# A feature-interaction tower on eight cores: layer 1 from eight x tiles and two copies of layer 0's output, and a first step cut in two

**Profiler page.** The page is one execution under the profiler, slowest core; times in us unless marked ns, Lnnn a source line. Parts: engine busy times, 40 slices in busy tenths (PEclk is TensorE's granted clock), DMA queues, the critical chain, the costliest instruction groups (busy, mean ns, idle before and its releaser), DMA issues.

```text
span 331.5 us, 3406 instructions; the slowest of 8 cores (324.8 to 331.5 us)
## 1 busy us (share of the span) xinstructions
PE 307.6 (93%) x912; PEld 171.1 (52%) x912; DVE 271.6 (82%) x240; ACT 191.4 (58%) x692; POOL 112.9 (34%) x104
## 2 busy tenths in 40 slices
PE   1893994899999999999999999999999999999997
PEld 0361433456555555556555645564556555555574
DVE  1343457799999989998999899999999899988840
ACT  1120311235896569666867687748684778478532
POOL 3781580024832583148423852286100000000000
PEclk9998797999999999999999999999999999999997
DMA  6557799959946894479565975598369800500000
GB/s 169 155 119 150 167 188 196 217 149 209 210 108 163 174 232 119 129 158 206 114 173 136 200 140 160 129 196 154 109 152 204 169 15 22 169 0 0 3 0 0
DMA packets 18245, 45.26 MB, mean 137 GB/s; under 512 B 4001, under 2 KB 10034, under 8 KB 16178
## 3 DMA queue, kind: packets, MB, share of 16 engines
q1 hardware_dynamic: 12450, 29.68, 39.7%
q0 software_dynamic: 4400, 12.06, 17.5%
q10 hardware_dynamic: 1376, 3.30, 3.8%
HBM read 29.31 MB, written 3.15 MB: 98 GB/s over the span
## 4 chain that ended last, share of the span: by engine, by line
PE 78%; DMA 3%; DVE 2%; ACT 2%; issue 1%; SPq 0%; DVEq 0%; ACTq 0%
PE Z_even L740 29%; PE Z_odd L740 27%; PE Z L740 15%; DMA hs<-hs 3%; PE G L752 2%; PE Z_odd L793 2%; PE S L760 1%; DVE low L639 1%; ACT r L514 1%; PE Z L720 1%; PE Z L766 1%; PE Z_even L766 1%; DVE raw L631 1%; ACT high L466 1%; DVE plain L631 0%
## 5 line engine op out<-in xcount | busy, mean ns | idle before, releaser
L466 ACT ACTIVATE high<-raw 128x1024 fp32r<-128x1024 f32 (+1 forms) x64 | 63.6, 1001 | 89.9 <-DVE raw L631 89.6
L422 POOL DMA_INDIRECT gath<-table,rows_sb x64 | 93.7, 1463 | 17.3 <-issue 17.0
L631 DVE TENSOR_TENSOR plain<-xs,hs 128x1024 f32<-128x1024 f32 (+1 forms) x56 | 85.3, 1523 | 0.2
L631 DVE TENSOR_TENSOR raw<-xs,hs 128x1024 f32<-128x1024 f32 x56 | 67.5, 1218 | 6.2 <-DMA hs<-hs 6.0
L639 DVE TENSOR_TENSOR low<-raw,high 128x1024 fp32r<-128x1024 f32 x56 | 68.4, 1222 | 3.7 <-ACT high L466 3.6
L740 PE MATMUL Z_odd<-plain,w_sb 128*128 128x512 f32 x144 | 66.1, 595 | 0.0
L740 PE MATMUL Z_even<-plain,w_sb 128*128 128x512 f32 x144 | 65.9, 595 | 0.0
L740 PE MATMUL Z<-plain,w_sb 128*128 128x512 f32 x128 | 60.2, 614 | 6.0 <-DVE plain L631 6.0
L503 ACT ACTIVATE direct<-direct 128x32 f32<-128x32 f32 x224 | 47.6, 214 | 0.2
L631 DVE TENSOR_TENSOR plain<-xs,y 128x2048 f32<-128x2048 f32 (+1 forms) x18 | 36.8, 2049 | 9.8 <-DMA xs<-fields_scratch 6.4
L740 PEld LDWEIGHTS Z<-plain,w_sb 128*128 128x128 f32 x128 | 25.0, 197 | 32.9 <-issue 24.9
(11 more groups left out here) (75 smaller groups left out, 265.6 us busy)
## 6 DMA issues: line engine op xcount, KB each, us to landing
hs<-hs SPq DMA_DIRECT2D x24, 448.0 KB
xs<-fields_scratch SPq DMA_DIRECT2D x15, 512.0 KB, 10.6
xs<-fields_scratch POOLq DMA_DIRECT2D x14, 512.0 KB, 7.3
fields_scratch<-gath SPq DMA_DIRECT2D x24, 128.0 KB, 2.2
xf<-fields_scratch SPq DMA_DIRECT2D x8, 256.0 KB, 5.5
y<-fields_scratch SPq DMA_DIRECT2D x14, 128.0 KB, 2.7
y<-fields_scratch POOLq DMA_DIRECT2D x14, 128.0 KB, 3.6
xf<-fields_scratch POOLq DMA_DIRECT2D x7, 256.0 KB, 5.3
```

The costliest lines, as they stand in the source:

```text
L422: nc.gpsimd.indirect_dma_start(gath[:, slot, g * D:(g + 1) * D], None, table, bass.IndirectOffsetOnAxis(rows_sb[:, at:at + 1], 0)).then_in ...
L466: nc.scalar.activation(to, src, ACT.Copy).then_inc(high_done, 1)
L631: nc.vector.tensor_tensor(to, in0, in1, ALU.mult).then_inc(done[KIND[q]], 1)
```

**Timings so far.**

| | before |
|---|---|
| time, median of 3 runs | 332.71 us (331.98 to 369.0) |
| time of the profiled execution | 333.29 us |
| its span, slowest of 8 cores | 331.5 us |
| TensorE busy | 307.6 us (93%) |
| VectorE busy | 271.6 us (82%) |
| ScalarE busy | 191.4 us (58%) |
| GpSimd busy | 112.9 us (34%) |
| data moved by DMA | 45.26 MB, mean 137 GB/s |
| SyncE's DMA queue (q1) | 29.68 MB |
| GpSimd's DMA queue (q0) | 12.06 MB |
| share of the chain that ended last: TensorE / DMA | 78% / 3% |

**Task.**

```python
e = jnp.stack([tbl_0[ids[:, 0]], ..., tbl_31[ids[:, 31]]], axis=1)      # (2048, 32 fields, 32)
def _cin(x, Ws, bs):                                                    # W0 128x(32*32), W1 128x(64*32), W2 1x(64*32)
    h = x
    directs = []
    for i, (W, b) in enumerate(zip(Ws, bs)):
        z = jnp.einsum('bhd,bmd,ohm->bod', h, x, W.reshape(O, H, F))
        z = jax.nn.relu(z + b[None, :, None])
        if i < n_layers - 1:
            h, direct = (z[:, :half, :], z[:, half:, :])
        else:
            direct = z
        directs.append(direct)
    return jnp.sum(jnp.concatenate(directs, axis=1), axis=-1)
h = jnp.concatenate([_cin(e, ...), dense_ctx], axis=1)                  # 128 + 1 + 16 columns
h = jnp.maximum(h @ W_top1 + b_top1, 0.0)                               # 512
h = jnp.maximum(h @ W_top2 + b_top2, 0.0)                               # 256
y = h @ W_top3
```

**Modification.**

- Steps: two of 16 rows, then seven of 32 rows. A short step is 512 columns wide and has its own order of layer 1's units.
- Layer 1's 16 tiles are eight x tiles times two copies of layer 0's output: the output itself and one turned by 32 partitions. Tiles 4 to 7 of x ("far") have a buffer of their own, `xh`.
- A partition holds field p // 4 of group p % 4, so that each load from scratch fills all 128 partitions; all of them, and the stores, go out on SyncE's queue. GpSimd's queue keeps the gathers.
- In the first step y and all four near x tiles are picked by TensorE; the selection matrices are built on the chip from a small ring of ones. Its folded tile is a plain f32 one of 64 partitions.
- Layer 2 reads the gathered rows where they lie, in one of three buffers, and no quarters (`xq`) are loaded.

```diff
+SHORT = ROWS // 2
 G_ROWS = ROWS // J
 W = ROWS * D
 HW, QW = W // 2, W // 4
-NX, NH, TURN = 4, 4, 4
+BANK = 512
+NX, NEAR, NH, TURN = 8, 4, 2, 32
 PLAIN, CUT = 0, 1
 
-OFF = (0, 0, F // 2, F // 2)
+OFF = (0, F // 4, F // 2, 3 * F // 4)
 FAR = (3, 7, 11, 15)
 FOLD = 2
-N0, N1 = NX + 1, NX * NH
+N0, N1 = NEAR + 1, NX * NH
 
 
 L0_UNITS = ((0, 2, PLAIN), (FOLD, 1, CUT), (3, 2, PLAIN))
-L0_FIRST = ((0, 1, PLAIN), (1, 1, PLAIN), (3, 1, PLAIN), (4, 1, PLAIN), (FOLD, 1, CUT))
+L0_FIRST = ((0, 1, PLAIN), (1, 1, PLAIN), (3, 1, PLAIN), (4, 1, PLAIN), (FOLD, 1, PLAIN))
+L1_SHORT = ((0, 1, PLAIN), (1, 1, PLAIN), (2, 2, PLAIN), (4, 2, CUT), (6, 2, PLAIN), (14, 2, CUT),
+            (12, 2, PLAIN), (8, 2, PLAIN), (10, 2, PLAIN))
 L1_UNITS = ((0, 1, PLAIN), (1, 1, CUT), (2, 1, PLAIN), (3, 1, PLAIN),
-            (4, 1, CUT), (5, 1, PLAIN), (6, 2, PLAIN),
-            (8, 1, CUT), (9, 1, CUT), (10, 1, PLAIN), (11, 1, CUT),
+            (8, 1, CUT), (9, 1, PLAIN), (10, 2, PLAIN),
+            (4, 1, CUT), (5, 1, CUT), (6, 1, PLAIN), (7, 1, CUT),
...
             (12, 2, PLAIN), (14, 1, CUT), (15, 1, CUT))
...
-    b, r = divmod(p, F)
+    r, b = divmod(p, J)
...
+def rows_of_steps(batch):
+
+    return [SHORT] * 2 + [ROWS] * (batch // ROWS - 1)
+
+
+def units_of(layer, s, rows):
+    if layer:
+        units = L1_UNITS if rows[s] == ROWS else L1_SHORT
+    else:
+        units = L0_UNITS if s else L0_FIRST
     return [(layer, s, *unit) for unit in units]
 
 
-def order(steps):
-
-    inside = 8
-    seq = units_of(0, 0)
-    for s in range(steps):
-        layer1 = units_of(1, s)
+def order(rows):
+
+    seq = units_of(0, 0, rows)
+    for s in range(len(rows)):
+        layer1 = units_of(1, s, rows)
+        inside = 8 if rows[s] == ROWS else 6
         seq += layer1[:inside]
-        if s + 1 < steps:
-            seq += units_of(0, s + 1)
+        if s + 1 < len(rows):
+            seq += units_of(0, s + 1, rows)
         seq += layer1[inside:]
...
-N_SELECT = 3
-WARM_UP, KEEP_WARM = 6, 4
+N_SELECT = NEAR + 1
+N_RING = 2 * P + 32
+WARM_UP, KEEP_WARM = 3, 2
...
-        gath = sb("gath", [P, 2, G_ROWS * D])
-        xs = sb("xs", [P, 2, NX, W])
+        ids_sb = sb("ids_sb", [P, 1 + GATHERS], i32)
+        rows_sb = sb("rows_sb", [P, GATHERS], i32)
+        gath = sb("gath", [P, 3, G_ROWS * D])
+        xs = sb("xs", [P, 2, NEAR * W])
+        xh = sb("xh", [P, NEAR * W])
         y = sb("y", [P, 2, W])
         xf = sb("xf", [P, 2, 2, HW])
-        xq = sb("xq", [P, 2, QW])
         hs = sb("hs", [P, 2, NH, W])
...
+        def x_tiles(s, i, n):
+
+            near, w = i < NEAR, WIDE[s]
+            if near:
+                return xs[:, s % 2, i * w:(i + n) * w]
+            at = (i - NEAR) * w + (s % 2 * NEAR * w if R[s] == SHORT else 0)
+            return xh[:, at:at + n * w]
+
+        def fields_at(s, row, dims, column=0):
+
+            flat = scratch[s % 2, 0:1, 0:1]
+            return bass.AP(flat.tensor, flat.offset + row * WIDE[s] + column, [[stride, n] for stride, n in dims])
+
+        def selection(i):
+
+            first, step = (J * FAR[0], J * (OFF[1] + FAR[1] - FAR[0])) if i is None else (J * i, J * OFF[1])
+            return bass.AP(ring_sb.tensor, ring_sb.offset + first, [ring_sb.ap[0], [1, J], [J, F], [step, J]])
+
+        def copies(s):
+
+            return 3 if s else 2
...
             def store_fields(s):
-                slot, nth = s % 2, s // 2
-                sp.wait_ge(gathered[slot], 16 * G_ROWS * (nth + 1))
-                if nth:
-
+                slot = s % 2
+                sp.wait_ge(gathered[s % 3], 16 * sum(GROUPS[s % 3:s + 1:3]))
+                if s >= 2:
                     if s > 2:
                         wait_y(sp, s - 2)
-                        wait_x_pair(sp, s - 2, 0)
-                    wait_fold(sp, s - 2)
-                    sp.wait_ge(xq_in[slot], 16 * nth)
-                    wait_x_pair(sp, s - 2, 1)
-                for c in range(3):
-                    sp.dma_start(scratch[slot, c * F:(c + 1) * F, :].rearrange("f (j k) -> (f j) k", j=J),
-                                 gath[:, slot, :]).then_inc(scratch_in[slot], 16)
-                sp.wait_ge(scratch_in[slot], 48 * (nth + 1))
+                        wait_fold(sp, s - 2)
+                    for pair in range(0 if s > 2 else NEAR // 2, NX // 2):
+                        wait_x_pair(sp, s - 2, pair)
+                qw = WIDE[s] // J
+                for c in range(copies(s)):
+                    sp.dma_start(fields_at(s, c * F, [(qw, P), (1, qw)]), gath[:, s % 3, 0:qw])\
+                        .then_inc(scratch_in[slot], 16)
+                sp.wait_ge(scratch_in[slot], stored_copies(s))
 
 
             def load_y(s):
                 if s >= 2:
                     wait_product(sp, END[0][s - 2])
-                y_half(sp, s, 0, y_in)
+                w = WIDE[s]
+                sp.dma_start(y[:, s % 2, 0:w],
+                             fields_at(s, OFF[0] + FAR[0], [(w, F), ((OFF[1] + FAR[1] - FAR[0]) * w, J), (1, w)]))\
+                    .then_inc(y_in[s % 2], 16)
 
             def load_x_pair(s, i):
                 if s >= 2:
-
-                    wait_product(sp, last_with(s - 2, NX * (NH - 1) + i + 1))
-                x_pair_half(sp, s, i, 0, x_in)
+                    if i < NEAR:
+
+                        wait_product(sp, last_with(s - 2, NX + (NEAR - 1 if R[s - 2] < R[s] else i + 1)))
+                    else:
+                        wait_product(sp, last_with(s - 1, NX + i + 1))
+                        if s == 2:
+                            wait_product(sp, last_with(0, NX + i + 1))
+                w = WIDE[s]
+                sp.dma_start(x_tiles(s, i, 2),
+                             fields_at(s, OFF[0] + i, [(w, F), (OFF[1] * w, J), (1, 2 * w)]))\
+                    .then_inc(x_in[s % 2][i // 2], 16)
 
             def load_fold(s):
-                fold_half(sp, s, 0, fold_in)
-
-            def load_quarters(s):
-                if s >= 2:
-                    sp.wait_ge(v_done, s - 1)
-                sp.dma_start(xq[:, s % 2, :], rows_of(s % 2, 0, [(QW, J), (W, F), (1, QW)]))\
-                    .then_inc(xq_in[s % 2], 16)
-
-
-            def spread_h(s):
-                slot = s % 2
+                w, hw = WIDE[s], WIDE[s] // 2
+                sp.dma_start(xf[:, s % 2, :, 0:hw], fields_at(s, 0, [(hw, P), (F // 2 * w, 2), (1, hw)]))\
+                    .then_inc(fold_in[s % 2], 16)
+
+            def turn_h(s):
+
                 sp.wait_ge(h_ready, 2 * (s + 1))
                 if s == 0:
                     sp.wait_ge(h_first_half, 2)
-                for t in range(1, NH):
-                    k = TURN * t
-                    for to, first, n in ((0, k, P - 16), (P - 16, P - 16 + k, 16 - k), (P - k, 0, k)):
-                        if n:
-                            sp.dma_start(hs[to:to + n, slot, t, :], hs[first:first + n, slot, 0, :])\
-                                .then_inc(h_in[slot][t], 16)
-
-            def load_step(s):
-                if s > 0:
-                    load_x_pair(s, 0)
-                if s == 0:
-                    load_x_pair(s, 2)
-                if s < 2:
-                    load_fold(s)
-                if s > 0:
-                    load_x_pair(s, 2)
-                load_quarters(s)
+                w = WIDE[s]
+                for to, first, n in ((0, TURN, P - TURN), (P - TURN, 0, TURN)):
+                    sp.dma_start(hs[to:to + n, s % 2, 1, 0:w], hs[first:first + n, s % 2, 0, 0:w])\
+                        .then_inc(h_in[s % 2], 16)
+
+            def load_far(s):
+                for i in range(NEAR, NX, 2):
+                    load_x_pair(s, i)
 
             store_fields(0)
-            load_step(0)
+            load_far(0)
             for s in range(STEPS):
                 if s + 1 < STEPS:
                     store_fields(s + 1)
                     load_y(s + 1)
-                    if s > 0:
-                        load_fold(s + 1)
-                spread_h(s)
-                if s + 1 < STEPS:
-                    load_step(s + 1)
+                    load_x_pair(s + 1, 0)
+                    load_fold(s + 1)
+                    load_x_pair(s + 1, 2)
+                turn_h(s)
                 if s == 0:
+                    load_far(1)
+                if s >= 2:
+                    load_far(s)
...
-            def load_second_halves(s):
-                slot = s % 2
-                pool.wait_ge(scratch_in[slot], 48 * (s // 2 + 1))
-                if s >= 2:
-                    wait_product(pool, END[0][s - 2])
-                y_half(pool, s, 1, y_second_in)
-                if s >= 2:
-                    fold_half(pool, s, 1, fold_second_in)
-                for i in (0, 2):
-                    if s >= 2:
-
-                        wait_product(pool, last_with(s - 2, NX * (NH - 1) + i + 1))
-                    x_pair_half(pool, s, i, 1, x_second_in)
-                    if s < 2 and not i:
```

(180 more changed lines are left out.)

180 lines of the change are left out of this document (87 added, 93 removed).

**Forecast.** TensorE was taken to decide from 72.89 us on, with gains only ahead of it. Layer 0 of the first full step ending at 67, plus 253, 2 for a later wait and 1 between span and time: 323 us, range 313 to 335.

**Outcome.** New time over old: 1.121, so slower.

The changed kernel is slower: 375.64 us (median of 4 runs, 370.63 to 377.89) against 332.35 us for the kernel before. The ratio is 1.121, 95% interval 1.108 to 1.134. The profiled execution took 377.39 us with a span of 375.6 us. This ratio rests on two runs of the changed kernel, 370.63 and 373.9 us; the other two, one of them the profiled one, lie 0.9 to 2% above them, too little to matter for a difference of 12%.

What follows compares the result with a forecast made beforehand.

Steps and rivals of the forecast that it cites:

- layer 0 of the first full step ends at 67 us: Start of the kernel: near 54 us without stalls, plus estimated stalls of 2, 6 and 5 us.
- what follows takes 253 us: After layer 0 of the first full step: 258.6 us before, less because 5.1 us of layer 1 remain instead of 10.8.
- 3 us for a later wait and the difference of span and time: Added at the end: 2 us for a later wait for the turned copy, 1 us between span and time.
- what followed 72.89 us took 258.6 us: Kernel before, from the end of layer 0 of its second step (72.89 us) on: the base for the 253 us.
- The head: Stretch ahead of 72.89 us, with three waits before; all gains were to come here, layer 0 ending at 67 us.
- four gathers fewer save 4.8 us: First gathers: the change halves them, four fewer at 1.2 us apart, 4.8 us in all.
- eight tiles ahead of the first that needs a turned copy: Layer 1's order: eight tiles were to run before the first needing a turned copy, whose wait took 10.31 us before.
- The other side: Full steps: one queue drains about 6 MB at 170 GB/s, 35.5 us a step, 340 us; slower by over 2% had 0.12.
- 200 GB/s if full: Loads before layer 0 of the first full step, some 10.5 MB: rate from 177 GB/s at 88% busy, 25 to 60 us.

**Why the prediction was wrong.**

I forecast 323 us, 313 to 335, faster by over 2% with a chance of 0.60; the time was 375.64 us, against 332.35 us before. The sum had three parts: layer 0 of the first full step ends at 67 us, what follows takes 253 us, and 3 us for a later wait and the difference of span and time.

**The main cause.** The changed kernel no longer loads quarters of the fields for layer 2 but reads the gathered rows where they lie, so a gather must wait until layer 2's product of three steps back has read its buffer. That product stands, in VectorE's order, right behind the first product that needs the turned copy of layer 0's output; the turned copy stands on SyncE's queue behind the next step's loads; these wait for the store of that step's gathers. The wait closes a loop: product, eight gathers (19 us until they have landed), store, loads, turned copy, product. One round takes 41.8 us on average where TensorE needs 34.13 us for a step. With a fourth buffer and nothing else the kernel took 345.48 us instead of 375.64: the loop costs 30 us, or 27 us against the two lowest runs of the changed kernel (370.63 and 373.9 us). With this wait added to the kernel before, and nothing else, it took 352.96 us instead of 332.26, its time in the runs beside.

**The second cause.** One constant lets ScalarE empty layer 0's PSUM tile one unit earlier in its order, ahead of the high part of a cut tile. ScalarE takes its instructions in order, so that high part, and TensorE behind it, wait until layer 0 is done and three activations of 1.1 us have run. A full step takes 36.15 us with it instead of 34.13: 2.0 us more, 1.4 us of them TensorE's wait for the high part. Putting the constant back in the kernel with four buffers brought it from 345.48 to 335.06 us; making this change alone in the kernel before brought that from 332.77 to 347.94 us. The Trainium skill ("Perfetto Trace Analysis", section "Tensor Engine Instruction (MATMUL, LD_WEIGHTS)") says that ScalarE, VectorE and GpSimd are "strict FIFO"; the trace agrees, with four buffers the high part starts 0.02 us after the last of the three activations.

**The step that failed** is "what followed 72.89 us took 258.6 us; 5.1 us of layer 1 are then left instead of 10.8, which makes 253 us". It took the steady state over from the kernel before, because TensorE's work in a step is the same. The work is the same, but whether TensorE sets the pace depends on the waits around it, and two of them had changed. From 73.44 us to the end of the changed kernel's span it was 302.2 us and not the 253 of the sum. The first of the two can be read in the diff above: `pool.wait_ge(v_done, s - 2)` where there was none. The other is a constant of ScalarE's order, `ACT_Z0` 2 for 3, in a line that the extract above doesn't show. I had priced neither; a round of the loop could have been added up from rows of the kernel before (gathers 1.2 us apart in the head and slower beside loads, a store 2.1 to 2.2 us, x tiles of 512 KB in 10.6 us).

**The head was forecast too short.** Layer 0 of the first full step ended at 73.44 us, not at 67. That four gathers fewer save 4.8 us was wrong: the first selection began at 15.45 us instead of 16.79, since the last of the four needed 6.8 us to land. I had also counted on eight tiles ahead of the first that needs a turned copy. That holds in the two short steps only; in a full step the order of layer 1 (`L1_UNITS`) has tile 8, the first that needs it, behind four tiles, as many as in the kernel before. The first three turned copies held VectorE up for 1.4, 4.8 and 8.0 us. With both causes taken out (335.06 us; its profile has a span of 333.3) layer 0 of the first full step ended at 74.9 us, the next one 35.5 us later instead of 34.13 - 5.7 = 28.4, and all later ones every 34.13 us. So the 5.7 us by which less of layer 1 was left were spent on the third turned copy, and the head gained nothing. Without the two causes, and with a fourth buffer, the change is worth nothing, 0.6% slower (0.2 to 1.0%), and not the 9 us that I forecast.

**The other side was named by the wrong mechanism.** As the way to a slower kernel I gave 340 us for a queue that can't carry eight x tiles (6 MB a step at 170 GB/s). One queue carried them at up to 397 GB/s in a slice of the steady state, and at 34.13 us a step once the two causes were out. The "200 GB/s if full" that I had worked out from 177 GB/s at 88% busy was no limit: with both causes out a full step moved 212 GB/s with the DMA engines 63% busy.

What was right: before, TensorE set the pace of the full steps, a step's tiles cost it the same after the change, and the turned copy stands behind the next step's loads on one ordered queue. That last point I took for a delay of some us at the start; it is a link of the loop. On ScalarE's queue, away from the loads, the turned copy landed 3.7 us after its issue instead of 11.8. The Trainium skill ("DMA: Bandwidth & Descriptors", section "Queues, rings and completion order") says that each DMA engine takes the descriptors of a ring in order, which agrees with these two numbers.

The cores of the changed kernel differ by 25.5 us (350.1 to 375.6) where they differed by 6.7 before. Most of it lies in the loop: on the fastest core layer 2's product ran at 84.66 us and, five rounds later, at 276.01, which is 38.3 us a round; on the slowest it ran at 90.72 and 300.36, 41.9 us a round. In these rounds the turned copy took 10.2 to 12.1 us on the chain of the first and 11.2 to 14.4 us on that of the second. Why it is slower on one core stays open.

Not tried: an order of a full step in which tiles 4 to 7, which need no turned copy, stand ahead of tile 8.

**What to carry to other kernels.**

When a copy is dropped and a buffer is read in place, its release moves to the last reader. Follow that new wait all the way round, through every in-order queue that it passes, until it meets itself, and compare the round with the time of a step; here one more buffer of 1 KB a partition was worth 27 to 30 us.

A position in an engine's order is as much a cost as an instruction: an instruction that waits for TensorE must not stand ahead of one that TensorE waits for. And equal work of the bottleneck engine says nothing of the time until the new waits have been priced.

**What the runs showed of the hardware.**

Full-width loads of 1 MB from HBM, all on SyncE's queue, moved 300 to 397 GB/s in slices of 5.5 us of the changed kernel, while the kernel before, with loads of half the partitions (512 KB) on two queues, stayed at 254 GB/s and below in such slices of its full steps. This was not tried by itself.

Eight gathers on GpSimd were issued 1.2 us apart at the start of the kernel before, but took 15.2 us from the first issue to the end of the seventh in a round of the changed kernel (91.77 to 106.93), with single ones of 0.94 to 3.04 us.

Behind idle stretches of 7.26 and 3.86 us (up to 91.06 and 132.67 us of the changed kernel) TensorE's granted clock was 0.50 from 90 to 94 us and from 133 to 135 us, and 1.00 from 96 and from 137 us. In the kernel before, whose TensorE had no idle time between 72.89 and 277.69 us, it was 1.00 throughout.
